# Score products contracted over 32 partitions on four row groups, with all four banks of a token tile filled in one go

## What was changed

Both score products contract over the 32 partitions of a group's four heads: query and spread K are sliced to `own = slice(g * GW, (g + 1) * GW)`, and the spread K holds only the four head places of its own group (a quarter of the columns), by a table `hm_own` that VectorE folds once from `hm`. In step S all four banks are claimed at once, the four masks are written first (layer 0 only) and the four products follow; the two semaphore steps stay, after groups 1 and 3. Scratch of the top-k step, which lay in K1, gets a tensor of its own.

```diff
--- before.py
+++ after.py
@@ -204,6 +204,7 @@
     w.row_no = sb("row_no", [P, NB * NT + UNROLL + 1])
     w.no_row = sb("no_row", [P, RW])
     w.hm = sb("hm", [P, 2, NH])
+    w.hm_own = sb("hm_own", [P, 2, HG])
     w.sel2 = sb("sel2", [S, 2, PAIRS2])
     w.sel1 = w.sel2[:, 0, 0:PAIRS1]
     w.pm1 = sb("pm1", [P, len(CUT1), GW])
@@ -245,9 +246,10 @@
     w.k1T = sb("k1T", [P, 2, S])
     w.v0 = sb("v0", [S, NB, P])
     w.v1 = sb("v1", [S, 2, P])
-    w.K0 = sb("K0", [P, 2, NH * S])
+    w.K0 = sb("K0", [P, 2, PAIRS1])
     w.V0 = sb("V0", [P, NB, NG, len(CUT1), GW])
-    w.K1 = sb("K1", [P, 2, NG, 2, HG, S])
+    w.K1 = sb("K1", [P, 2, 2, HG, S])
+    w.topk = sb("topk", [P, 3 * NB * NT * S + 2 * NT * RW])
     w.V1 = sb("V1", [P, 2, NG, len(CUT2), GW])
 
     w.shifted = sb("shifted", [P, 2, NT * NH * S])
@@ -296,6 +298,7 @@
     w.wg_scaled = sem("wg_scaled")
     w.exponent_set = sem("exponent_set")
     w.setup_done = sem("setup_done")
+    w.own_heads = sem("own_heads")
     w.outputs1 = [sem(f"outputs1_{k}") for k in range(NB)]
     w.outputs3 = [sem(f"outputs3_{k}") for k in range(NB)]
     w.result = sem("result")
@@ -306,7 +309,7 @@
     w.live = w.g1[:, 4:7]
     w.tile_rows = w.qT[:, 0:2].rearrange("p k n -> p (k n)")[:, 0:UNROLL * RW].rearrange("p (t d) -> p t d", d=RW)
     w.tile_y, w.tile_rowsT = tile4(w.qT[:, 2]), w.xnT[:, 0]
-    idle = w.K1[:, :, :, :, :, :].rearrange("p k g c h j -> p (k g c h j)")
+    idle = w.topk
     n = NB * NT * S
 
     w.rows2 = idle[:, 3 * n:3 * n + 2 * NT * RW].rearrange("p (k t d) -> p k t d", k=2, t=NT)
@@ -496,18 +499,18 @@
     def scores(self, k, qT, masked, t):
 
         pe, w, s = self.pe, self.w, self.s
-        for half in range(2):
-            u = (k * NT + t) * 2 + half
-            pair = (2 * half, 2 * half + 1)
-            self.claim(*pair)
-            for g in pair:
-                bank = w.pa[:, g, 0:PAIRS1]
-                if masked:
-                    pe.matmul(bank, w.identb[:, :], bcast(w.maskb[:, t, :], 1, HG), start=True, stop=False)
-                mm = pe.matmul(bank, qT[:, t * P:(t + 1) * P], w.K0[:, k % 2, g * PAIRS1:(g + 1) * PAIRS1],
-                               start=not masked, stop=True)
-            mm.then_inc(s.score_full, 1)
-            self.read_by(s.score_used, u + 1, *pair)
+        u = (k * NT + t) * 2
+        self.claim(*range(NG))
+        if masked:
+            for g in range(NG):
+                pe.matmul(w.pa[:, g, 0:PAIRS1], w.identb[:, :], bcast(w.maskb[:, t, :], 1, HG), start=True, stop=False)
+        for g in range(NG):
+            own = slice(g * GW, (g + 1) * GW)
+            mm = pe.matmul(w.pa[:, g, 0:PAIRS1], qT[own, t * P:(t + 1) * P], w.K0[own, k % 2, :],
+                           start=not masked, stop=True)
+            if g % 2:
+                mm.then_inc(s.score_full, 1)
+                self.read_by(s.score_used, u + g // 2 + 1, g - 1, g)
 
     def attend(self, k, piece):
 
@@ -874,8 +877,8 @@
 
     def spread(self, out, kT, which):
 
-        hm = self.w.hm[:, which, :]
-        return self.pool.tensor_tensor(out.rearrange("p (h j) -> p h j", j=S), bcast(kT, 1, NH), bcast(hm, 2, S), ALU.mult)
+        hm = self.w.hm_own[:, which, :]
+        return self.pool.tensor_tensor(out.rearrange("p (h j) -> p h j", j=S), bcast(kT, 1, HG), bcast(hm, 2, S), ALU.mult)
 
 
 
@@ -998,7 +1001,8 @@
             for g in range(NG):
                 u = (k * nc2 + i) * NG + g
                 q.claim(g)
-                pe.matmul(w.pa[0:n, g, :], w.K1[:, k % 2, g].rearrange("p c h j -> p (c h j)")[:, c:c + n], w.qT[:, k],
+                own = slice(g * GW, (g + 1) * GW)
+                pe.matmul(w.pa[0:n, g, :], w.K1[own, k % 2].rearrange("p c h j -> p (c h j)")[:, c:c + n], w.qT[own, k],
                           start=True, stop=True).then_inc(s.att_full, 1)
                 q.read_by(s.att_exped, u + 1, g)
 
@@ -1170,6 +1174,8 @@
         g.rstd_x(k, s.xn0_ready)
 
     def spread0(k):
+        if k == 0:
+            pool.wait_ge(w.own_heads, 1)
         pool.wait_ge(s.ta_out, filled(ORDER_A, FILLS_A, "P1", k))
         g.spread(w.K0[:, k % 2], w.k0T[:, k, :], 0).then_inc(s.keys_ready, 1)
 
@@ -1199,8 +1205,7 @@
         if k >= 2:
             pool.wait_ge(s.att_full, len(CUT2) * NG * (k - 1))
         for c in range(2):
-            pool.tensor_tensor(w.K1[:, k % 2, :, c], bcast(w.k1T[:, c, :], 1, NH).rearrange("p (g h) j -> p g h j", g=NG),
-                               bcast(w.hm[:, 1, :].rearrange("p (g h) -> p g h", g=NG), 3, S), ALU.mult).then_inc(s.keys1_ready, 1)
+            g.spread(w.K1[:, k % 2, c].rearrange("p h j -> p (h j)"), w.k1T[:, c, :], 1).then_inc(s.keys1_ready, 1)
 
     def bias1(k, piece):
         if piece:
@@ -1232,6 +1237,8 @@
             return
         if k == 0:
             dve.wait_ge(w.loaded_ctx, 16 * N_CTX)
+            dve.tensor_reduce(w.hm_own[:, :, :], w.hm[:, :, :].rearrange("p w (g h) -> p w h g", g=NG), AX.X,
+                              ALU.add).then_inc(w.own_heads, 1)
         d.take_td()
         d.td_done(dve.tensor_tensor(w.v0[:, k, :], w.td[0:S, 0:P], row(w, "v0")[0:S], ALU.add))
         dve.sem_inc(s.v_ready, 1)
```

## The program it belongs to

```python
# layers 0 (masked) and 3 (no mask, x's norm as query, 16 heads)
scores = jnp.einsum('bhnd,bhmd->bhnm', Q, K) / jnp.sqrt(jnp.float32(D))
scores = jnp.where(mask == 0, -jnp.inf, scores)
attn = jax.nn.softmax(scores, axis=-1)
out = jnp.einsum('bhnm,bhmd->bhnd', attn, V)
# layer 1: two key sets, softmax over the 512 queries
K_ = jnp.concatenate([_split_heads(K1p), _split_heads(K2p)], axis=1)
scores = jnp.einsum('bqd,bkd->bqk', Q_, K_) / np.sqrt(DIM)
A = jax.nn.softmax(scores, axis=1)
out = Q_ + jnp.einsum('bqk,bkd->bqd', A, V_)
```

## The kernel as it stood

| what | value |
|---|---|
| time before, median of 3 | 885.98 us (884.52 to 886.09) |
| profiled execution, span | 892.1 us |
| TensorE busy | 677.2 us, 76% |
| TensorE weight loads | 425.8 us, 48% |
| VectorE busy | 617.7 us, 69% |
| ScalarE busy | 300.6 us, 34% |
| GpSimd busy | 214.5 us, 24% |
| chain that ended last | DVE 39%, PE 39%, issue 6%, POOL 4%, ACT 4% |
| on that chain: L1001 (layer 1 scores), L507 (scores of layers 0 and 3) | 5%, 4% |

### Profiler output for the unedited kernel

The page is one execution under the profiler, slowest core; times in us unless marked ns, Lnnn a source line. Parts: engine busy times, 40 slices in busy tenths (PEclk is TensorE's granted clock), DMA queues, the critical chain, the costliest instruction groups (busy, mean ns, idle before and its releaser), DMA issues.

```text
span 892.1 us, 12363 instructions
## 1 busy us (share of the span) xinstructions
PE 677.2 (76%) x3521; PEld 425.8 (48%) x3521; DVE 617.7 (69%) x1965; ACT 300.6 (34%) x695; POOL 214.5 (24%) x225
## 2 busy tenths in 40 slices
PE   3798877888788898857599456678787893299990
PEld 2455453553332433225499324445454553299980
DVE  4737686867686476876455776788978867467673
ACT  4131222235324354432277142114131251134332
POOL 4021001202022122112334521110112037333441
PEclk9998989899979889975599756699898995599995
DMA  8999999100000000000112510000000001111215
GB/s 281 236 166 150 168 171 155 17 0 1 0 2 24 1 0 13 1 0 12 43 54 65 208 67 0 0 1 1 0 2 0 3 22 45 51 45 50 64 54 165
DMA packets 70359, 52.17 MB, mean 58 GB/s; under 512 B 5248, under 2 KB 67644, under 8 KB 70057
## 3 DMA queue, kind: packets, MB, share of 16 engines
q1 hardware_dynamic: 66729, 44.26, 26.7%
q0 software_dynamic: 3584, 7.37, 2.5%
HBM read 22.07 MB, written 29.55 MB: 58 GB/s over the span
## 4 chain that ended last, share of the span: by engine, by line
DVE 39%; PE 39%; issue 6%; POOL 4%; ACT 4%; DMA 3%; DVEq 2%; SPq 2%; POOLq 0%; ACTq 0%
DVE x L671 10%; PE pa L1833 6%; PE pa L1001 5%; PE pa L524 4%; PE py L539 4%; PE pa L507 4%; DVE shifted L697 3%; DVE g L695 3%; PE py L1842 3%; DVE nmax L1331 3%; DVE bn_st L607 3%; PE td L482 3%; POOL rows L872 2%; DVE xnT L706 2%; PE py L1012 2%
## 5 line engine op out<-in xcount | busy, mean ns | idle before, releaser
L671 DVE SCALAR_TENSOR_TENSOR x<-pa,gate,x 128x128 f32<-128x128 f32 x256 | 89.7, 350 | 25.0 <-PE pa L561 16.2
L857 POOL TENSOR_TENSOR rstd_x<-var,mhalf 128x4 f32<-128x4 f32 x32 | 32.7, 1021 | 286.1 <-DVE var L614 286.1
L814 ACT ACTIVATE xn_rows<-x,shift_x,rstd_x 128x128 f32<-128x128 f32 x128 | 52.6, 484 | 113.2 <-POOL shift_x L859 113.2
L1697 POOL DMA_INDIRECT outputs<-qT,dest x64 | 63.8, 997 | 108.9 <-DVE dest L1780 94.3
L1833 PE MATMUL pa<-xnT,shifted 128*128 128x128 f32 x672 | 87.2, 286 | 1.5 <-ACT xnT L1794 1.5
L1833 PEld LDWEIGHTS pa<-xnT,shifted 128*128 128x128 f32 x672 | 83.3, 202 | 2.3 <-DVE shifted L1737 1.2
L1001 PE MATMUL pa<-qT,K 128*128 128x512 f32 (+1 forms) x160 | 78.9, 631 | 6.3 <-DVE x L671 5.5
L1126 ACT ACTIVATE prob<-pa,nmax 128x512 f32<-128x512 f32 (+1 forms) x80 | 54.6, 686 | 63.9 <-DVE nmax L1331 62.4
L1331 DVE TENSOR_REDUCE nmax<-pa 128x1 f32<-128x512 f32 (+1 forms) x80 | 53.7, 687 | 25.2 <-PE pa L1001 24.6
L561 PE MATMUL pa<-W,xnT 128*128 128x512 f32 x128 | 66.2, 654 | 4.9 <-DVE x L671 3.6
L831 ACT ACTIVATE prob<-pa 128x512 f32<-128x512 f32 (+1 forms) x96 | 49.0, 599 | 41.8 <-PE pa L524 41.7
(11 more groups left out here) (225 smaller groups left out, 1172.2 us busy)
## 6 DMA issues: line engine op xcount, KB each, us to landing
rows<-no_row SPq DMA_DIRECT2D x2, 10320.0 KB, 113.8
qT<-rows SPq DMA_DIRECT2D x80, 64.5 KB
big<-in_big SPq DMA_DIRECT2D x1, 4288.0 KB, 14.3
big<-in_big SPq DMA_DIRECT2D x1, 4112.0 KB, 14.4
prob<-outputs SPq DMA_DIRECT2D x12, 256.0 KB, 4.6
x<-in_x SPq DMA_DIRECT2D x4, 256.0 KB, 6.4
W<-in_W SPq DMA_DIRECT2D x2, 512.0 KB, 3.5
outputs<-qT,dest POOLq DMA_INDIRECT x64, 2.3
```

The source lines that it names most:

```text
L671: ins = dve.scalar_tensor_tensor(w.x[:, k, t, :], w.pa[:, u % 4, j * P:(j + 1) * P], gate[:, t, e:e + 1], w.x[:, k, t, :], ALU.mult, ALU.add)
L1697: pool.indirect_dma_start(w.outputs[:, :], bass.IndirectOffsetOnAxis(ap=w.dest[:, j:j + 1], axis=0), w.tile_y[:, j, :], None).then_inc(s.y ...
```

## A guess before measuring

The prediction took the chain of waits to be mostly DVE and PE, with DVE setting the pace in runs of score tiles. It summed 886 + 19 - 14.5, about +4, and predicted 890 us, range 872 to 902.

## Timing with the edit

The kernel now needs 7.9% more time.

The changed kernel takes 959.28 us (median of 4 runs, 952.5 to 959.95) against 886.04 us (884.52 to 886.88) of the kernel before, measured with it: a ratio of 1.0787, 95% interval 1.0737 to 1.0837, or 73 us more. The profiled execution has a span of 958.1 us. That of the kernel before, 892.1 us, lies a few us above its timed launches, so differences between those two traces come out somewhat smaller than differences between times.

A forecast was written before the change was run, and what follows sets the result against it.

The forecast's parts named there:

- Slower: Sign of the prediction for the whole kernel: slower had chance 0.56, faster 0.32, same 0.12.
- what one tile waits: Score tiles directly following another: the fill begins after both subtractions, costing 0.9 to 1.1 us each, some 19 times, +19 us.
- Tiles that follow other work: Score tiles that follow other work are ready 0.2 to 0.4 us sooner, 13 times: -4 us.
- The gain in layer 1: Second attention: its 20 chunks drop from 3.70 to about 1.2 us on PE; only a wait and chunk starts shorten, -5 us.
- the four products would overlap: TensorE score products: row groups were expected to overlap like the 32-column groups, whose four products end together after 1.06 us.
- Work behind a shorter fill starting sooner: On PE, work behind a shorter fill of the score banks starts sooner: -4 us.
- The smaller spread on GpSimd: The first spread on GpSimd shrinks from 2.26 us to a quarter: -1.5 us.
- The strongest way to the other side: PE limits second attention beside expert products: 2.5 us less in half of 20 chunks, 25 us; about 872 us; faster 0.32.

## Afterwards

### Why the prediction was wrong

I predicted 890 us with a range of 872 to 902; the kernel took 959.28 us. "Slower" was right, the size was not.

**Main cause.** Two things in the scores of layers 0 and 3: the lost overlap of TensorE and VectorE, about 33 us, and TensorE's lower clock, about 22 us. The row groups in layer 1 cost 14 us more. The evidence: with one claim of all four banks TensorE can no longer fill a pair while VectorE works on the other. This part alone, with the products unchanged, made the kernel 54.1 us slower (941.53 us), and VectorE's wait for scores grew by 54.7 us. The row groups, which shorten the fill, bring TensorE's clock down: 0.93 to 0.73 in layer 0, 0.91 to 0.69 in layer 3. With both parts in these scores the kernel took 942.59 us, so the shorter products gained nothing on the unshortened ones. When unused full-size products were added behind them, the clock rose from 0.78 and 0.70 to 0.94 and 0.87 and the time fell by 21.7 us to 920.87 us; the 33.4 us that stay are the lost overlap, with whatever the added products cost by themselves. The two are not independent: the lower clock is dear because the fill now stands on the path. With row groups and the banks filled in pairs as before, layer 3 took 144.9 us at clock 0.73, against 143.5 at 0.91. The same row groups in layer 1 alone cost 13.7 us (901.32 us), with the overlap there untouched and the clock down from 0.92 to 0.74. The scores of layers 0 and 3 alone and layer 1 alone add up to 68.8 of the 73.2 us.

**The step that failed: what one tile waits, and no term for the clock.** Some 19 tiles that follow another were to cost 0.9 us without masks and 1.1 us with them, 19 us in all; the fill itself was put at 0.9 and 1.3 us, with every duration taken at the upper clock. The number of tiles was nearly right: 15 follow another at once and 4 behind a short step, and in the changed kernel 21 tiles that follow another have VectorE waiting at their start. But it waits 1.65 to 1.75 us at the 10 unmasked ones and 2.81 to 2.93 us at the 11 masked ones, 48.0 us instead of 19. With unused products added, and the clock up, it waits mostly 1.08 and 1.73 us, 30.8 us at the same 21 tiles. So the forecast was 0.2 to 0.4 us a tile short even at the upper clock (0.25 us go by between the last subtraction and the first mask), and the lower clock lengthens the wait by half again and more. The lower clock came on top of all else that TensorE does in the stretches, too: the transposes of the shifted scores went from 46.7 to 57.0 us busy, at the same count.

**Tiles that follow other work, 4 us less,** came to less: four of them have VectorE waiting in both kernels, 12.95 us before and 11.53 us after.

**The gain in layer 1 had the wrong sign.** That the four products would overlap was right: the x8 of a chunk went from 3.70 us to 1.14 us at the upper clock. TensorE's next product starts 1.07 us after the first of them (221.74 less 220.67), and before it did so after 3.63 us (214.58 less 210.95), 3.4 times. The Trainium skill (TensorE: Matmul & The Clock Gate, section "Why this matters for your kernels") gives 3.07 times for four 32-row products of 512 columns. The trace agrees and does a little better. That a chunk would gain little was right too, since VectorE and the sums of values set it. But TensorE's clock was down to 0.75 over the stretch, and two things on a chunk's path grew with it: four of the sums' instructions went from 1.05 to 1.92 us, and the first score, which came 1.16 us after its product began, came after 1.89 us. One chunk took 7.08 us instead of 5.87. With the row groups in layer 1 alone, a chunk took 5.55 us where the clock was up, and the five that can be compared took 0.7 us more than before together; most of the loss lay where blocks of chunks begin and end. The forecast of 5 us less became 13.7 us more. With unused products added and the clock at 0.89 a chunk took 5.48 us, which is what the mechanism is worth when the clock stays. How much of the 13.7 us is the clock is not settled: with those products the stretch of layer 1 fell from 184.9 to 179.4 us, but the kernel took 897.06 us, 4 us less, with intervals that overlap, and at the start of each block they stood in the way of the next chunk.

**Work behind a shorter fill starting sooner, 4 us less,** was not measured apart; what the runs do show of TensorE's work there is that it was itself slower. **The smaller spread on GpSimd** was right in size, 2.26 us to 0.70 us, and off the path: the first one starts at about 14 us, the first masks at 31 us, so its 1.5 us gained nothing.

**The strongest way to the other side,** layer 1 being TensorE's limit next to the expert products and giving 25 us, is refuted by the change of layer 1 alone: 13.7 us slower. By the sum's own terms it would have given 874.5 us, not 872.

### What to carry to other kernels

Before making a TensorE product shorter, ask what happens to TensorE in the time it leaves. In this kernel VectorE sets the pace in the scores; the shorter products only thinned out TensorE's work, its clock fell, and everything else on TensorE that does lie on the path paid. And don't give up a two-pair ping-pong between TensorE and VectorE for a faster fill: the faster fill is then on the path in full, here at the lower clock. If row groups are wanted, keep the pairs and look at the granted clock; in the unmasked layer 3, pairs with row groups took 144.9 us, where untouched that stretch took 141.3 to 143.7 us in three traces. Pairs with a pair's masks ahead of its two products were not tried.

### What the runs showed of the hardware

- TensorE stayed at 1.2 GHz while it waited for nothing: with masks and 32-partition products in turn the rows have it busy 4.00 us of 4.00 (with modelled ends) at a granted clock of 0.50. With full products in the same order, the kernel before had 0.93 over the stretch.
- Adding work made the kernel faster: 192 more instructions that nobody reads (96 in each layer, 73.5 us busy), 21.7 us less.
- Unchanged work took longer where the clock was lower: layer 1 as it was took 171.4 us at clock 0.96 (in the kernel with only the scores of layers 0 and 3 changed) and 176.6 us at 0.92 (in the kernel before).
- A 128-partition mask and a 32-partition product in turn, both into the same bank, took 0.95 us a bank at the upper clock, where mask and full product took 0.65 us, and 1.69 us at the lower clock, where they took 1.25 us (the first bank of the kernel before, 32.71 less 31.46 us). Why was not tested.
- The recorded clock can't be trusted at the very start: in the kernel with row groups filled in pairs it reads 1.00 from 36 to 56 us while a bank takes the same 1.69 us as at 98 us, where it reads 0.50. A mean clock of layer 0, which begins at 32 us, can therefore come out too high.
